# Waits of two VectorE operations in the scan of a Mamba-2 block, set on the matmul that each depends on

**Profile.** The page is one execution under the profiler, slowest core; times in us unless marked ns, Lnnn a source line. Parts: engine busy times, 40 slices in busy tenths (PEclk is TensorE's granted clock), DMA queues, the critical chain, the costliest instruction groups (busy, mean ns, idle before and its releaser), DMA issues.

```text
span 9085.8 us, 105395 instructions; the slowest of 8 cores (8948.0 to 9085.8 us)
## 1 busy us (share of the span) xinstructions
PE 5248.0 (58%) x22944; PEld 2296.1 (25%) x22944; DVE 4338.1 (48%) x11279; ACT 1899.7 (21%) x3892; POOL 60.0 (1%) x117
## 2 busy tenths in 40 slices
PE   0058988534544445345335444444359889888888
PEld 0023333212222222122112222222123333333333
DVE  2036566455454454553654554554532122356564
ACT  0024333211211211212112112112112212233232
POOL 1000000000000000000000000000000000000000
PEclk6579999755655656556556556556569889999999
DMA  9953434200200101002002001001014444344444
GB/s 178 208 148 113 128 117 125 78 1 1 64 1 24 41 1 43 22 1 64 1 1 64 1 9 56 1 24 41 1 50 129 128 126 129 118 132 126 127 130 123
DMA packets 191418, 652.82 MB, mean 72 GB/s; under 512 B 21472, under 2 KB 46176, under 8 KB 179552
## 3 DMA queue, kind: packets, MB, share of 16 engines
q1 hardware_dynamic: 174672, 590.41, 20.8%
q0 software_dynamic: 16176, 55.66, 4.2%
HBM read 629.56 MB, written 72.09 MB: 77 GB/s over the span
## 4 chain that ended last, share of the span: by engine, by line
PE 40%; DVE 33%; issue 15%; DMA 7%; ACT 2%; DVEq 2%; SPq 0%; ACTq 0%; POOL 0%; POOLq 0%
PE ps L252 40%; DVE arena L588 4%; DVE arena L583 4%; DVE arena L784 4%; DVE hstate L1040 3%; DVE arena L592 3%; DVE arena L937 2%; DVEq L92 2%; DVE arena L993 2%; DVE arena L1006 2%; DVE arena L1015 2%; DVE arena L1119 2%; DMA arena<-wffn 1%; DMA cffn<-arena 1%; DMA arena<-wm 1%
## 5 line engine op out<-in xcount | busy, mean ns | idle before, releaser
L252 PE MATMUL ps<-arena,wk 128*128 128x512 f16 x15552 | 3683.8, 398 | 1060.0 <-DMA wk<-cffn 499.0
L252 PEld LDWEIGHTS ps<-arena,wk 128*128 128x128 f16 x15552 | 1547.9, 101 | 3187.6 <-issue 1865.7
L252 PE MATMUL ps<-arena 128*64 128x128 f16 (+1 forms) x1568 | 475.7, 303 | 1539.3 <-DVE arena L937 1508.6
L1056 ACT ACTIVATE arena<-arena 128x128 f32<-128x128 f32 x1024 | 318.2, 311 | 2530.3 <-DVE arena L993 2530.3
L993 DVE TENSOR_SCALAR arena<-ps,arena 128x128 f32<-128x128 f32 x1024 | 359.2, 351 | 829.8 <-PE ps L252 593.7
L583 DVE SCALAR_TENSOR_TENSOR arena<-arena,prm,ps 128x512 f32<-128x512 f32 x512 | 382.4, 747 | 636.3 <-ACT arena L581 547.5
L252 PEld LDWEIGHTS ps<-arena 128*64 128x64 f16 (+1 forms) x1568 | 198.8, 127 | 1781.2 <-issue 1717.6
L578 ACT ACTIVATE arena<-ps,prm 128x512 f32<-128x512 f32 x512 | 352.4, 688 | 525.1 <-DVE arena L588 506.6
L588 DVE SCALAR_TENSOR_TENSOR arena<-arena,prm 128x512 f32<-128x512 f32 x512 | 384.4, 751 | 53.6 <-DVE arena L583 0.5
L252 PE MATMUL ps<-arena,ones 128*128 128x128 f16 (+1 forms) x832 | 244.5, 335 | 280.7 <-ACT arena L1104 155.1
L999 DVE TENSOR_TENSOR arena<-arena,ps 64x128 f16<-64x128 f16 x1024 | 285.0, 278 | 182.5 <-DVE arena L993 95.4
(11 more groups left out here) (123 smaller groups left out, 3861.0 us busy)
## 6 DMA issues: line engine op xcount, KB each, us to landing
wk<-cffn SPq DMA_DIRECT2D x512, 512.0 KB, 3.9
wk<-cm SPq DMA_DIRECT2D x256, 512.0 KB, 3.7
wk<-cip SPq DMA_DIRECT2D x136, 512.0 KB, 3.6
wk<-cop SPq DMA_DIRECT2D x64, 512.0 KB, 3.8
arena<-wffn POOLq DMA_DIRECT2D x16, 1024.0 KB, 15.1
cffn<-arena SPq DMA_DIRECT2D x16, 1024.0 KB, 9.2
arena<-wm POOLq DMA_DIRECT2D x16, 1024.0 KB, 12.9
cm<-arena SPq DMA_DIRECT2D x16, 1024.0 KB, 6.0
```

What stands on the lines that cost most here:

```text
L252: e.matmul(a, l, r, start=st, stop=sp, tile_position=tp),
L1056: sD[s] = B.E("s", lambda e, s=s: e.activation(Dex[s % 2], e1[s % 2], AF.Exp), waits=[(s_v, ve1[s])], inc=s_s)
```

**Timings so far.**

| what | value |
|---|---|
| median of 2 runs | 9306.36 us (9265.15 to 9347.58) |
| profiled execution, its own time | 9087.47 us |
| span of its slowest core | 9085.8 us |
| granted TensorE clock, die 0 and die 1 | 0.715 and 0.706 |
| TensorE matmul busy | 5248.0 us, 58% |
| VectorE busy | 4338.1 us, 48% |
| ScalarE busy | 1899.7 us, 21% |
| L993 and L999 (VectorE), 1024 each, busy | 359.2 and 285.0 us |

**Reference program.**

```python
xBC = jax.nn.silu(conv)
A = -jnp.exp(A_log)
def step(h, inp):
    x_t, dt_t, B_t, C_t = inp
    dA = jnp.exp(dt_t * A)
    h = h * dA[:, :, None, None] + (dt_t[:, :, None] * x_t)[..., None] * B_t[:, None, None, :]
    y = jnp.einsum('bhpn,bn->bhp', h, C_t)
    return (h, y)
_, ys = jax.lax.scan(step, h0, (xsT, dtT, BT, CT))
```

**Patch.** e1 (L993) waits for the broadcasts of its own step in place of TensorE's last matmul of that step. Cd (L999) waits for the same broadcasts, and from step 2 on also for the y matmuls of head s-2, which read the Cd buffer that it writes. No other wait and no order of instructions is changed.

```diff
                     if s < 32 and "srelu" not in DBG_SKIP:
                         bk = s % 2
-                        w0 = [(s_t, tslot[s]), (s_s, sv1)]
+                        w0 = [(s_t, tD[s]), (s_s, sv1)]
                         if s >= 2:
                             w0.append((s_s, sD[s - 2]))
                             w0.append((s_v, vG[s - 2]))
...
                     if s < 32:
                         bk = s % 2
+                        w0 = [(s_t, tD[s])]
+                        if s >= 2:
+                            w0.append((s_t, tY[s - 2]))
                         vCd[s] = B.E("v", lambda e, bk=bk, s=s, qo=qo: e.tensor_tensor(
                             Cd16[s % 2], xbc[17][0:64, qo:qo + 128], ps[bk][0:64, 128:256],
-                            ALU.mult), waits=[(s_t, tslot[s])], inc=s_v)
+                            ALU.mult), waits=w0, inc=s_v)
```

**Outcome.** The kernel now needs 3.5% less time.

The changed kernel takes 8885.52 us (median of 11 runs, 8794.75 to 9074.25) against 9296.37 us of the kernel before (10 runs, 9093.82 to 9429.45). The ratio is 0.965 with an interval of 0.951 to 0.979; it is taken over the executions in which neither die ran at a distinctly lower clock, the medians over all, and so the two differ.

The account below looks back on a forecast made before the run. VectorE was taken to set the scan's period, with TensorE idle until the G product; 480 pairs x 0.65 = 312 us plus about 10 us for first steps gave 320 us, 3.4%: 8970 us predicted, 8760 to 9070.

Parts of the forecast that it names:

- one place, e1 of the even step: Mamba scan: L993 of the even step idles 1.20 us until the Y matmuls are done; 593.7 us in 499 waits.
- the 1.20 us: Idle of VectorE before L993 in the even step, until Y is done, though its broadcast was written earlier.
- 0.72 us in the even step: Gain per pair of steps: Cd can start at Y's signal, about 4005.28 us, and not at 4006.00.
- The price of a wait: VectorE in the scan: one wait costs about 0.07 us; Cd's second wait costs that in the odd step.
- The sum: Scan: 480 pairs x 0.65 = 312 us, and about 10 us for the 32 first steps: 320 us, 3.4%.
- 10 us for the first steps of the blocks: First step of each of the 32 scan blocks: no longer waits for a transpose, about 10 us gained.
- the start of e1: Even step of the scan: L993 can start when L937 (G) ends, at about 4004.27 + 0.17 us.
- The rival: Scan: Cd takes over the whole wait, its second wait adds 0.07 us in 960 steps; about 9370 us; slower 0.02.

**Why the prediction was right.**

It forecast 8970 us, 8760 to 9070, with faster by over 2% as the likely case; the kernel took 8885.52 us, 0.965 of the time before, with an interval that ends at 0.979, close to that 2%.

**What bounds the scan.** The prediction said that VectorE sets the period and that it waits for TensorE at one place, e1 of the even step. That held: VectorE was busy for 2511.0 us in the scan before and 2512.9 us after, and the 333.8 us that it idled less before e1 and Cd came out as 329.1 us of the scan. Between Cd of the even step and the next G a pair kept its length but for 0.07 us (3.60 before, 3.67 after), so the rest of the pair gave and took nothing. The main cause of the outcome is that e1 runs under the y matmuls instead of behind them. With e1's new wait alone, and Cd on its old one, the scan of 4831.1 us shrank by 357.4 us and the time to 0.962 of the kernel before; with Cd's new waits alone the scan grew by 60.8 us.

**What Cd takes over.** The prediction said that Cd still has to wait for y, because y reads the buffer that Cd overwrites, and that only part of the 1.20 us would be won for that reason: 0.72 us in the even step. Over all pairs Cd came 0.75 us earlier behind the G product (1.42 in place of 2.17). With a third Cd buffer, so that Cd need not wait for y, it came to 1.13, and the scaling behind it gained 0.13 us only.

**The price of a wait.** The prediction put a further wait ahead of an operation at 0.07 us. With Cd's new waits alone Cd idled 70.8 us more over 960 added waits, 0.074 each. That price is paid where the wait is met after VectorE's own work is done; in the even step of the changed kernel Cd idled 0.53 us with its two waits and 0.53 with the old single one. By the Trainium skill, "VectorE: DVE Perf Modes", section "The DRAIN you can't avoid", eight chained copies took the same time with a semaphore after each as with one after the last. No run here repeats that case; what cost 0.074 us here was a further wait instruction ahead of one operation.

**The sum.** Forecast were 480 pairs at 0.65 us (0.72 won in the even step, 0.07 lost in the odd one) and 10 us for the first steps of the blocks, 320 us. Measured were 0.68 us a pair (0.75 won, 0.07 lost), 325 us, and 7.8 us for the 32 first steps (1.50 us idle before e1, then 1.26). The time from the first to the last e1 fell by 329.1 us in the mean over the cores. Each term held; the smallest, 10 us, came out at 7.8. By the ratio of 0.965, 3.5% of 9296.37 us is about 325 us (193 to 457 by the interval), so the whole time alone gives the gain only to some 40%; the time from the first to the last e1 is what settles it. One step was misjudged, the start of e1: put 0.17 us behind the end of G, it starts 0.10 us behind it (0.43 us of G, 0.53 from start to start), which costs nothing, since Cd waits for y anyway.

**What was set too high.** Taking 320 us off the median of two runs, 9306.36 us, gives 8986; the prediction went to 8970 without a term for the rest. The medians of ten and eleven runs lie 411 us apart, 82 more than the scan gave. What a core is granted behind the scan can make that much: in one execution of the changed kernel that work took 2552 us on a core at a granted clock of 0.84 and 2333 us on another at 0.94. The scan's gain is settled by the runs; the rest of the 411 us is not shown to come from the change.

**The rival.** A slower kernel was to come about if Cd took over the whole wait. Cd took 204.0 us of the 537.8 us that e1 lost: some 170 are the 0.35 us by which its idle grew in the even step (0.18 to 0.53), since e1's own 0.35 us and its waits now lie under the y matmuls, and 35 are its second wait in the odd step (0.18 to 0.25). The rival's price of 0.07 us was to be paid in all 960 steps; it was paid in the 480 odd ones alone. In full it shows only in the kernel with Cd's new waits alone, where the scan grew by 60.8 us.

**What to carry to other kernels.**

A wait is best set on the instruction that made the data or that last read the buffer, not on the last one that the engine had issued by then; what this is worth is how much work fits under the matmuls in between, not the length of the wait that goes away, since the next operation with a real dependence stops there. Two waits on one counter need only the later of the two: the old single wait of Cd, for TensorE's last matmul of the step, implied both new ones. With that put back beside e1's new wait a pair took 5.03 us in place of 5.10, some 33 us in all. Where a buffer's reader is what is left to wait for, one more buffer moves the wait on by one operation, here for 0.11 us a pair, some 52 us. Waits are best priced over all pairs: the one pair read first had the next operation 0.06 us later than the mean, and the forecast of the third buffer came out at nearly twice its worth.

**What the runs showed of the hardware.**

VectorE's idle ahead of an operation that waits for its own last one grew with the number of waits: 0.10 us for e1 behind G, where the other waits had passed while G ran, 0.17 for Cd with one further wait, 0.24 with two, 0.38 for e1 with four. That fits some 0.10 us for the engine's own signal and 0.07 us for each further wait that it meets after it. The same price stands behind y's end (the end of its second matmul in the timeline): Cd started 0.11 us after it where y was its last wait, the scaling 0.18 us where one more wait followed, and e1 of the kernel before 0.32 us where three more followed. A wait that is passed while the engine is still at work, or while it stands at another wait, costs nothing that these rows show.

In one execution, under one program, the granted TensorE clock behind the scan differed from core to core, 0.84 on one and 0.94 on another, for a difference of 219 us. Where a change acts in one stage, the length of that stage on each core tells more than the whole span.
